# A graph layer on one core: three tiles of rows move from TensorE to GpSimd in the last turn, and waits that others imply are dropped

## What was changed

In the last turn (chunks 120 to 123) TensorE takes 4, 4, 3 and 2 tiles in place of 4 each, so GpSimd gathers 9, 9, 10 and 11. The gathers' indices, until now loaded pair by pair of chunks into a buffer that is used again (62 transfers of 13 KB), are loaded in two transfers to a tile that holds all of them: the first turn's, and later all others. Waits that other waits imply are left out on SyncE, GpSimd, ScalarE, VectorE and TensorE.

```diff
+PE_LAST = (4, 4, 3, 2)
 def pe_tiles(t, u):
     if isinstance(t, int):
-        return PE_FIRST[u] if t == 0 else PE_TILES[u]
+        return PE_FIRST[u] if t == 0 else PE_LAST[u] if t == TURNS - 1 else PE_TILES[u]
     return PE_TILES[u]
...
-        idx_pair = [sb(f"idx_pair{h}", [P, PAIR, TILES_PER_CHUNK], I32) for h in range(PAIRS)]
+        idx_all = sb("idx_all", [P, N_CHUNKS, TILES_PER_CHUNK], I32)
...
         @block.sync
-            for h in range(PAIRS):
-                sp.dma_start(idx_pair[h][:, :, :], src_t[:, h * PAIR:(h + 1) * PAIR, :]).then_inc(idx_loaded[h], 16)
+            sp.dma_start(idx_all[:, 0:SLOTS, :], src_t[:, 0:SLOTS, :]).then_inc(first_idx_loaded, 16)
...
             def load_pair(t, h):
-                for u in range(h * PAIR, end):
-                    sp.wait_ge(gathered[u], 16 * pool_through(t - 1, u) if isinstance(t, int) else
-                               t * (16 * pool_tiles(1, u)) + 16 * (pool_tiles(0, u) - pool_tiles(1, u)))
-                sp.dma_start(idx_pair[h][:, :, :], src_t[:, rows, :]).then_inc(idx_loaded[h], 16)
-
                 sp.wait_ge(summed, t * SLOTS + end)
                 sp.dma_start(edge_pair[h][:, :, :, :], edges_t[:, rows, :, :]).then_inc(edge_loaded[h], 16)
 
+            sp.dma_start(idx_all[:, SLOTS:, :], src_t[:, SLOTS:, :]).then_inc(late_idx_loaded, 16)
...
         @block.gpsimd
+            pool.wait_ge(first_idx_loaded, 16)
             pool.wait_ge(h_stored, 16 * N_GROUPS)
             def gather_chunk(t, u):
-                pool.wait_ge(idx_loaded[u // PAIR], t * 16 + 16)
+                if (t, u) == (1, 0):
+                    pool.wait_ge(late_idx_loaded, 16)
                 pool.wait_ge(summed, t * SLOTS + (u + 1))
...
         @block.scalar
-                act.wait_ge(edge_loaded[u // PAIR], t * 16 + 16)
+                if u % PAIR == 0 or first(t):
+                    act.wait_ge(edge_loaded[u // PAIR], t * 16 + 16)
-                act.wait_ge(key_loaded[u // PAIR], t * 16 + 16)
+                if u % PAIR == 0 or first(t):
+                    act.wait_ge(key_loaded[u // PAIR], t * 16 + 16)
...
         @block.vector
-                dve.wait_ge(key_loaded[u // PAIR], t * 16 + 16)
+                if u % PAIR == 0:
+                    dve.wait_ge(key_loaded[u // PAIR], t * 16 + 16)
-                dve.wait_ge(masks_made, t + 1)
+                if u == 0:
+                    dve.wait_ge(masks_made, t + 1)
             def sum_edges(t, u):
-                dve.wait_ge(selected, pe_before(t, u, pe_tiles(t, u)))
-                if u > 0 or not first(t):
-                    dve.wait_ge(parted, t * SLOTS + u)
+                if alone(t, u):
+                    dve.wait_ge(selected, pe_before(t, u, pe_tiles(t, u)))
             def part_edges(t, u):
-                if u > 0 or not first(t):
-                    dve.wait_ge(ends_ready, t * SLOTS + u)
             def accumulate(t, u, base=None, scattered_through=0, behind=False):
-                dve.wait_ge(accumulated, t * SLOTS + u + 1)
+                if u % PAIR == 0 or not behind:
+                    dve.wait_ge(accumulated, t * SLOTS + u + 1)
...
         @block.tensor
             def scatter_chunk(t, u):
-                pe.wait_ge(onehot_ready, c + 1)
```

More of the change, by code:

```diff
@@ L204, in build @@
         outside_i = sb("outside_i", [1, 1], I32)
-        idx_pair = [sb(f"idx_pair{h}", [P, PAIR, TILES_PER_CHUNK], I32) for h in range(PAIRS)]
+        idx_all = sb("idx_all", [P, N_CHUNKS, TILES_PER_CHUNK], I32)
+        idx_again = sb("idx_again", [P, TILES_PER_CHUNK], I32)
         edge_pair = [sb(f"edge_pair{h}", [P, PAIR, TILES_PER_CHUNK, D]) for h in range(PAIRS)]
-        idx = [idx_pair[u // PAIR][:, u % PAIR, :] for u in range(SLOTS)]
         edge = [edge_pair[u // PAIR][:, u % PAIR, :, :] for u in range(SLOTS)]
@@ L303, in build @@
         selected = sem("selected")
-        idx_loaded = [sem(f"idx_loaded{h}") for h in range(PAIRS)]
+        first_idx_loaded = sem("first_idx_loaded")
+        late_idx_loaded = sem("late_idx_loaded")
         edge_loaded = [sem(f"edge_loaded{h}") for h in range(PAIRS)]
@@ L314, in build @@
         act_hots = sem("act_hots")
-        onehot_ready = sem("onehot_ready")
         scattered = sem("scattered")
@@ L341, in build, with gather_rows @@
         again_stored = sem("again_stored")
-        def gather_rows(u, tiles, signal, released=None):
+        def gather_rows(u, idx, tiles, signal, released=None):
             for r in range(tiles):
@@ L349, in gather_rows @@
                     out=gath[u][:, r, :], out_offset=None, in_=h_table,
-                    in_offset=bass.IndirectOffsetOnAxis(ap=idx[u][:, r:r + 1], axis=0),
+                    in_offset=bass.IndirectOffsetOnAxis(ap=idx[:, r:r + 1], axis=0),
                 ).then_inc(signal, 16)
@@ L510, in _ @@
                     sp.wait_ge(g_free, c + 1)
-                    sp.dma_start(idx_pair[0][:, 0:1, :], src_t[:, bass.ds(c, 1), :]).then_inc(g_idx_loaded, 16)
+                    sp.dma_start(idx_again[:, :].rearrange("p (c r) -> p c r", c=1), src_t[:, bass.ds(c, 1), :]
+                                 ).then_inc(g_idx_loaded, 16)
                     sp.dma_start(edge_pair[0][:, 0:1, :, :], edges_t[:, bass.ds(c, 1), :, :]).then_inc(g_edge_loaded, 16)
@@ L563, in gather_chunk @@
                 n, m = pool_tiles(t, u), pe_tiles(old_t, old_u)
-                gather_rows(u, n, gathered[u], {i * n // m: pe_before(old_t, old_u, i) + (1 + CANDS_FREE) for i in range(m)})
+                gather_rows(u, idx_all[:, t * SLOTS + u, :], n, gathered[u], {i * n // m: pe_before(old_t, old_u, i) + (1 + CANDS_FREE) for i in range(m)})
             pool.sem_inc(summed, SLOTS)
@@ L579, in _ @@
                     pool.sem_inc(slot_taken, 1)
-                    gather_rows(0, TILES_PER_CHUNK, g_gathered)
+                    gather_rows(0, idx_again, TILES_PER_CHUNK, g_gathered)
         @block.scalar
@@ L896, in combine @@
                                         .to_broadcast([P, ENDS, WIN]),
-                                        ALU.is_equal).then_inc(onehot_ready, 1)
+                                        ALU.is_equal)
             def sum_edges(t, u):
@@ L943, in window_base, with accumulate @@
                 return dve.value_load(base_i[0:1, bass.ds(t * SLOTS + u, 1)], min_val=0, max_val=N_NODES - 1)
-            def accumulate(t, u, base=None, scattered_through=0):
+            def accumulate(t, u, base=None, scattered_through=0, behind=False):
                 if base is None:
@@ L964, in chunk @@
                     for n in late:
-                        accumulate(*back(t, u, n), scattered_through=n - late[-1])
+                        accumulate(*back(t, u, n), scattered_through=n - late[-1], behind=True)
                 if since >= 1:
```

## What the kernel has to compute

```python
def ref(x, src, dst, edge_attr, W1, b1, W2, b2):      # x 6250x64, edges 206250x64, dst sorted
    h = jnp.maximum(_layernorm(x, axis=-1), 0.0)
    msg = jax.nn.relu(h[src] + edge_attr)
    agg = jax.ops.segment_sum(msg, dst, num_segments=h.shape[0])
    z = jax.nn.relu((h + agg) @ W1 + b1)
    return x + (z @ W2 + b2)
```

## The kernel as it stood

| | us |
|---|---|
| time, median of 3 runs (1452.99 to 1455.25) | 1453.73 |
| time of the profiled execution | 1452.41 |
| its span in the trace | 1450.6 |
| TensorE matmul busy | 1402.5 (97%) |
| VectorE busy | 1284.0 (89%) |
| GpSimd busy | 1076.1 (74%) |
| ScalarE busy | 828.5 (57%) |

### Its profile

The page is one execution under the profiler, slowest core; times in us unless marked ns, Lnnn a source line. Parts: engine busy times, 40 slices in busy tenths (PEclk is TensorE's granted clock), DMA queues, the critical chain, the costliest instruction groups (busy, mean ns, idle before and its releaser), DMA issues.

```text
span 1450.6 us, 21766 instructions
## 1 busy us (share of the span) xinstructions
PE 1402.5 (97%) x7617; PEld 699.3 (48%) x7617; DVE 1284.0 (89%) x2122; ACT 828.5 (57%) x934; POOL 1076.1 (74%) x1135
## 2 busy tenths in 40 slices
PE   5898999999999999999999999999999999999995
PEld 3444555555555555544444444444444444444442
DVE  8798999989888998888888898888889888888886
ACT  7755566556555665555555555556555565555650
POOL 4777777777777777777777777777777777777774
PEclk9999999999999999999999999999999999999997
DMA  5222223222232232332323323233232232322321
GB/s 202 57 70 77 83 67 92 77 76 85 65 92 82 72 92 58 91 92 62 92 59 92 92 61 92 59 91 92 60 92 62 89 92 62 92 65 85 92 54 24
DMA packets 70478, 115.70 MB, mean 80 GB/s; under 512 B 30560, under 2 KB 36448, under 8 KB 70368
## 3 DMA queue, kind: packets, MB, share of 16 engines
q1 hardware_dynamic: 33648, 75.60, 15.8%
q0 software_dynamic: 35712, 36.64, 11.1%
q10 hardware_dynamic: 1008, 2.06, 0.4%
HBM read 110.87 MB, written 3.34 MB: 79 GB/s over the span
## 4 chain that ended last, share of the span: by engine, by line
POOL 47%; PE 32%; issue 15%; DVE 4%; DMA 1%; DVEq 0%; POOLq 0%; ACTq 0%; ACT 0%
POOL gath L348 46%; PE ps_cand L1120 30%; PE ps_cand L1098 1%; DVE parts L922 1%; DVE ends L932 1%; DVE picked L873 1%; DVE gath L879 1%; DMA gath<-h_table,idx_pair 1%; PE ps L377 1%; POOL xh L392 0%; PE ps L409 0%; DVE keyhot L759 0%; POOLq L347 0%; PE ps L402 0%; DVEq L943 0%
## 5 line engine op out<-in xcount | busy, mean ns | idle before, releaser
L348 POOL DMA_INDIRECT gath<-h_table,idx_pair x1116 | 1064.4, 954 | 355.5 <-issue 335.5
L1120 PE MATMUL ps_cand<-table_hi,keyhot 128*128 128x448 f16 x3444 | 1219.0, 354 | 14.2 <-DVE picked L873 6.5
L1120 PE MATMUL ps_cand<-table_lo,keyhot 128*128 128x448 f16 x3444 | 1216.9, 353 | 0.0
L1120 PEld LDWEIGHTS ps_cand<-table_hi,keyhot 128*128 128x128 f16 x3444 | 336.2, 98 | 376.4 <-DVE picked L873 45.2
L1120 PEld LDWEIGHTS ps_cand<-table_lo,keyhot 128*128 128x128 f16 x3444 | 337.6, 98 | 295.1 <-issue 2.2
L651 ACT ACTIVATE ps_edge<-edge_pair 128x832 f32<-128x832 f32 x123 | 106.7, 868 | 557.5 <-DVE parts L922 557.5
L662 ACT ACTIVATE keyhot<-key_pair,key_bias 128x512 f16<-128x512 f16 x615 | 388.4, 707 | 19.7 <-PE ps_cand L1120 19.6
L873 DVE TENSOR_TENSOR picked<-ps_cand,cand_mask 128x448 f32<-128x448 f32 x496 | 305.1, 615 | 4.5 <-PE ps_cand L1120 2.0
L879 DVE TENSOR_REDUCE gath<-picked 128x64 f32<-128x448 f32 x496 | 303.8, 612 | 4.4
L666 ACT ACTIVATE keyhot<-keyhot,hot_bias 128x2560 f16<-128x2560 f16 x123 | 298.7, 2429 | 4.0
L922 DVE SCALAR_TENSOR_TENSOR parts<-ps_edge,side 128x832 f32<-128x832 f32 x246 | 239.3, 1014 | 0.0
(11 more groups left out here) (85 smaller groups left out, 162.3 us busy)
## 6 DMA issues: line engine op xcount, KB each, us to landing
edge_pair<-edges_t SPq DMA_DIRECT2D x62, 832.0 KB, 4.3
gath<-h_table,idx_pair POOLq DMA_INDIRECT x1116, 2.4
key_pair<-key_table SPq DMA_DIRECT2D x61, 256.0 KB, 3.6
h_table<-xh SPq DMA_DIRECT2D x7, 224.0 KB, 3.0
part_x<-x_t SPq DMA_DIRECT2D x29, 48.0 KB
out<-part_out SPq DMA_DIRECT2D x29, 48.0 KB
idx_pair<-src_t SPq DMA_DIRECT2D x62, 13.0 KB, 1.7
xh<-x_rows ACTq DMA_DIRECT2D x4, 224.0 KB, 4.8
```

Of the source, the lines that this page charges most:

```text
L348: nc.gpsimd.indirect_dma_start(out=gath[u][:, r, :], out_offset=None, in_=h_table, in_offset=bass.IndirectOffsetOnAxis(ap=idx[u][:, r:r + ...
L1120: last = nc.tensor.matmul(bank[:, 0:D * CAND], keyhot[u % 2][:, a, i * P:(i + 1) * P], half[:, a, :, :].rearrange("p d b -> p (d b)"), sta ...
```

## Expected

The prediction took GpSimd's gathers to bound the kernel: three more at 1.25 us add 3.7 us, with nothing given back or taken off. It forecast 1457.1 us, range 1452.6 to 1458.8.

## Measured

New time over old: 1.0023, so close to no change.

| | before | after |
|---|---|---|
| time, median of 30 runs | 1454.14 us (1451.26 to 1455.68) | 1457.76 us (1455.73 to 1459.39) |
| time of the profiled execution | 1452.41 us | 1459.42 us |
| its span | 1450.6 us | 1457.6 us |

The ratio after to before is 1.0023, with a 95% interval of 1.0018 to 1.0029: slower by 3.3 us, with an interval of 2.6 to 4.2 us (1454.14 us times 0.0018 and 0.0029). The two medians themselves are 3.6 us apart.

A forecast was written before the change was run, and what follows sets the result against it.

The forecast's parts named there:

- GpSimd as the limit: Whole kernel: GpSimd's gathers bound it from first to last, with only a 0.30 us gap between them.
- TensorE's 9.58 us: At the end: TensorE's idle time before its scatter at 1436.12, read as TensorE having time to spare.
- What TensorE and VectorE give back: Last turn: the tiles taken from TensorE and VectorE were done before the last gather landed, so they give nothing back.
- The dropped waits and the index transfers: Waits and 60 index transfers lie on engines not the limit; GpSimd's lost wait per chunk shows no time; nothing taken off.
- The strongest way to the other side: Chunk ends: waits before the next chunk lengthen gathers; dropping one wins say 8 us, giving about 1449.4 us.
- VectorE's key comparison: Chunk ends: long gathers stand beside it, as one of 0.99 us at 1412.94; the comparison stays.
- the 3.7 us of the gathers: Last turn: three gathers added to GpSimd, each 0.94 us plus the 0.30 us gap, 1.25 us, together 3.7 us slower.
- up to 5 us: GpSimd's longer gathers: possible gain bounded at some 11 us; nothing taken off in the likeliest case, this much in the range.

## Looking back

### Why the prediction was right

**The main cause.** The change makes the kernel slower because it gives three more gathers to GpSimd, for whose last gather the end of the kernel waits. GpSimd gathers one tile every 1.25 us (0.94 us of work and a gap of 0.30 us), without waiting for any other engine from its first gather to its last, so three more end 3.75 us later. With those three tiles moved and nothing else changed the kernel took 1458.69 us against 1455.18 us, 3.6 us more by the ratio (1.0025, 1.0015 to 1.0036); the whole change cost 3.3 us (1.0023, 1.0018 to 1.0029).

**GpSimd as the limit: right.** The prediction said that GpSimd's gathers bound the kernel from the first to the last, and read this from idle time and not from busy time. GpSimd is busy for 74% of the span and TensorE for 97%, so by those shares it looks right to take tiles from TensorE. But GpSimd's idle time was the same gap of 0.30 us behind every gather, and the longest wait put down to TensorE was no longer than the gap; VectorE stood idle for 1.98 us before its last addition until the last gather had landed. TensorE's 9.58 us, which the prediction names beside it, is another wait: it ended with VectorE's work on chunks before the last, before that gather had landed. TensorE had time to spare all the same. Eight tiles moved in place of three cost 10.0 us (7.9 to 12.4), 1.25 us each, which is the price read from the rows.

**What TensorE and VectorE give back: nothing, as forecast.** After the change VectorE is idle for 6.73 us before it adds the last chunk's edges, 1.98 us before the change, and TensorE for 13.02 us before its scatter of the chunks ahead of the last, 9.58 us before. The tail behind VectorE's last addition is 12.6 us in both.

**Fewer gathers pay, though not in full.** With three gathers of the last chunk left out the kernel was 2.8 us faster (ratio 0.9981, 0.9972 to 0.9990), and in that trace VectorE goes on to the last addition without idle time. So of the 3.75 us that GpSimd ends sooner about 2.0 us count, VectorE's idle time of before; beyond that VectorE, which also picks TensorE's tiles, is the limit. Those three tiles were fetched by nobody; what it costs to give them to TensorE, and so more work to VectorE, was not run.

**The dropped waits and the index transfers: nothing, as forecast.** With these alone and the tiles put back the kernel took 1454.33 us against 1455.18 us (ratio 0.9995, 0.9986 to 1.0004). That bounds what they can win at 2.0 us and what they can lose at 0.6 us. The wait that GpSimd lost had not been holding it: the explicit semaphore instruction in its queue, one per chunk, lasted 43 ns before and 17 ns after, but it ran well ahead of the gathers (the last at 1410.2 us in the kernel before, where the last chunk's first gather starts at 1425.56 us), and the gaps stayed at 0.30 us.

**The strongest way to the other side fell.** It was that the longer gather at the end of a chunk comes from the waits in front of the next chunk, so that dropping one would win some 8 us and bring the time to 1449.4 us, below the stated range. With the waits dropped and the tiles back, the gain was 2.0 us at most, 74 chunks still ended with a longer gather, 75 before, and the mean gather was 955 ns against 954. The longer gathers at chunk ends go with VectorE's key comparison, which the prediction had named beside them; the last section has the numbers.

**What the sum left out.** The predicted 1457.1 us was 3.4 us over the 1453.73 us that it started from, 0.3 us less than the 3.7 us of the gathers; no step of the prediction says why. That it comes so near to the measured 3.3 us is luck, since the interval of 2.6 to 4.2 us holds 3.4 and 3.7 alike. The range, 1452.6 to 1458.8 us, reached below the time before because up to 5 us were allowed for GpSimd's longer gathers; no such gain can be seen. One reading would have misled: the two profiled executions are 7.0 us apart, of which 1.09 us is a later first gather and 2.2 us longer gathers. The runs give no ground to put either down to the change. The first gather started at 33.36 us with three tiles moved alone, at 33.71 us with eight moved and at 33.00 us with three gathers left out, and these three keep the old transfers and waits; with waits and transfers alone it was 33.96 us. The kernel before, at 32.30 us, is the early one of six traces. The longer gathers sum to 11.7 us over an even pace of 1.248 us in the kernel before and to 13.9 us after, but to 11.3 us with three tiles moved alone, 15.4 us with eight, 12.8 us with three gathers left out, and 13.6 us with waits and transfers alone. Each is one execution, and they differ by more among kernels with the old waits than between before and after; if waits and transfers cost 3.3 us, the kernel with these alone would have shown it, and it lost 0.6 us at most.

### What to carry to other kernels

Where two engines share a job, look at which result is waited for at the point where the two meet, and not at busy shares: the engine that is waited for must not get more of it. A gap that follows every instruction is part of that instruction's price; here it makes 0.94 us into 1.25 us, and 74% busy into an engine with no time left. Take a price of under half a per cent from medians, and from one profile only the parts that can be laid against the others.

### What the runs showed of the hardware

**A gather's interval ends before its rows are there.** After the change the last gather runs from 1442.59 to 1443.53 us, and the addition that waits for it starts at 1445.02 us, 1.5 us later. The Trainium skill says why, in "Perfetto Trace Analysis", section "DMA Instruction — SWDGE (GPSIMD)": the end that the profile gives is when the descriptors have been generated and not when the data has moved. The trace agrees.

**A gather beside VectorE's comparison of keys takes longer.** Forecast only in that the long gathers stand there: in nearly all cases the length of such a gather follows the start of VectorE's f16 comparison (L761 after, L759 before) to a hundredth or two of a microsecond. Two pairs from the timeline after:

```profile
1246.51 1.10 POOL L349 DMA_INDIRECT gath<-h_table,idx_all  x1 [0.30 <-issue]
1246.71 0.60 DVE L761 TENSOR_SCALAR keyhot<-key_pair,key_iota 128x512 f16<-128x512 f16 x2
...
1280.32 0.61 DVE L761 TENSOR_SCALAR keyhot<-key_pair,key_iota 128x512 f16<-128x512 f16 x2
1280.48 1.00 POOL L349 DMA_INDIRECT gath<-h_table,idx_all  x1 [0.30 <-issue]
```

And one from the kernel before, in which the comparison begins 0.04 us ahead of the gather and costs nothing:

```profile
622.26 0.62 DVE L759 TENSOR_SCALAR keyhot<-key_pair,key_iota 128x512 f16<-128x512 f16 x2
622.30 0.94 POOL L348 DMA_INDIRECT gath<-h_table,idx_pair  x1 [0.30 <-issue]
```

Over the chunks between 200 and 1390 us of the kernel before, all 73 gathers that are longer by over 0.02 us run beside a comparison. A comparison that begins 0.24 us ahead of a gather adds nothing, at 0.16 us ahead 0.06 us, at 0.09 us ahead 0.13 us, and from 0.07 to 0.04 us ahead nothing again but for one case (the gather of 1.36 us at 1289.60 us, beside which VectorE also makes a mask, L808); where it begins after the gather's start, at 0.09 us 0.03 to 0.05 us, at 0.22 us 0.18 us, and from 0.24 us on nothing. That looks like a few moments in a gather at which GpSimd needs something that each of the comparison's two instructions holds while it runs; this is an inference, and no run shows it. VectorE's relu and its sum over tiles (L922, L932), which also run beside gathers, lengthen none of the 523 that they meet there.

In the first turn the same relu does. There it reads the edges from the tile `xh`, which the kernel allocates in SBUF as it does `side`; later it reads them from `ps_edge`, in PSUM. From the kernel before:

```profile
47.04 3.16 DVE L922 SCALAR_TENSOR_TENSOR parts<-xh,side 128x832 f32<-128x832 f32 x2
47.49 1.95 POOL L348 DMA_INDIRECT gath<-h_table,idx_pair  x1 [0.30 <-issue]
...
1428.75 1.95 DVE L922 SCALAR_TENSOR_TENSOR parts<-ps_edge,side 128x832 f32<-128x832 f32 x2
1429.30 0.94 POOL L348 DMA_INDIRECT gath<-h_table,idx_pair  x1 [0.30 <-issue]
```

The gather takes 1.95 us in place of 0.94, and the two relu instructions 3.16 us in place of 1.95. It is so in all six traces: the gather beside this relu takes 1.94 to 2.25 us. The Trainium skill, "GPSIMD Engine Reference", section "1. Specifications", names SBUF interfaces that GpSimd shares with VectorE, with contention for VectorE's instructions in a 2-port performance mode or with two inputs in SBUF. The trace agrees for the relu, which lengthens a gather with two inputs in SBUF and not with one; in which mode the comparison runs no trace here shows, and moving it between gathers was not tried.
